# The first attention unit searched in fp32 from padded projections, ahead of its bf16 parts

**Trace summary.** One profiled execution on the slowest core, in us unless ns is written; L12 is line 12 of the kernel. 1 busy time (PEld: TensorE's weight loads), 2 busy tenths in 40 slices (PEclk: granted clock), 3 DMA queues, 4 the chain that ended last, 5 costly groups with the idle time before them and its releaser, 6 DMA issues.

```text
span 288.3 us, 4353 instructions; the slowest of 8 cores (284.0 to 288.3 us)
## 1 busy us (share of the span) xinstructions
PE 264.1 (92%) x1586; PEld 100.4 (35%) x1586; DVE 209.0 (72%) x427; ACT 162.5 (56%) x317; POOL 55.9 (19%) x83
## 2 busy tenths in 40 slices
PE   7696953999999999999999999999999999999992
PEld 2234312554442323232232323232332423256461
DVE  3773681699899898888789889799998252536731
ACT  2144211545555777777676868677776777715600
POOL 9630012239058020012002003002030300002100
PEclk9898795799999999999999999999999999999957
DMA  6227354000002484310000001000001000000101
GB/s 147 53 67 195 113 166 119 0 3 4 0 4 65 100 239 149 113 40 2 2 1 2 5 2 38 2 0 1 2 6 39 4 0 0 0 2 0 55 28 39
DMA packets 8613, 13.01 MB, mean 45 GB/s; under 512 B 3512, under 2 KB 5432, under 8 KB 8260
## 3 DMA queue, kind: packets, MB, share of 16 engines
q1 hardware_dynamic: 8584, 12.65, 15.7%
HBM read 9.30 MB, written 3.19 MB: 43 GB/s over the span
## 4 chain that ended last, share of the span: by engine, by line
PE 78%; DVE 7%; DMA 7%; SPq 5%; issue 1%; ACT 0%
PE ps L746 22%; PE ps L703 21%; PE ps L721 18%; PE ps L661 5%; DVE hm L1241 4%; DMA q_scratch<-parts_all 3%; SPq L381 3%; DMA k_scratch<-parts_all 2%; PE ps L807 2%; PE ps L627 2%; DVE xn L1081 1%; PE ps L638 1%; PE ps L594 1%; PE ps L561 1%; PE ps L620 1%; SPq L360 1%
## 5 line engine op out<-in xcount | busy, mean ns | idle before, releaser
L1241 DVE TENSOR_REDUCE hm<-ps 128x1 f32<-128x512 f32 x256 | 159.7, 682 | 32.6 <-PE ps L721 32.2
L958 ACT ACTIVATE probs<-ps 128x512 f32<-128x512 f32 x256 | 135.1, 599 | 61.3 <-PE ps L703 61.3
L703 PE MATMUL ps<-Qs,Ks 111*128 111x512 bf16 (+1 forms) x352 | 95.7, 329 | 7.8 <-DMA Qs<-mparts 7.6
L721 PE MATMUL ps<-Ks,Qs 108*128 108x512 bf16 x256 | 97.5, 394 | 5.5 <-DVE hm L1241 2.6
L746 PE MATMUL ps<-probs,V 128*32 128x512 f32 (+1 forms) x704 | 71.6, 487 | 0.0
L703 PEld LDWEIGHTS ps<-Qs,Ks 111*128 111x128 bf16 x352 | 31.2, 101 | 71.2 <-ACT probs L958 39.6
L721 PEld LDWEIGHTS ps<-Ks,Qs 108*128 108x128 bf16 x256 | 25.0, 100 | 40.2 <-DVE hm L1241 24.1
L1362 POOL TENSOR_TENSOR mparts<-mts,ones 16x128 bf16<-16x128 f32 (+1 forms) x22 | 8.6, 390 | 151.3 <-ACT mts L897 139.4
L746 PEld LDWEIGHTS ps<-probs,V 128*32 128x32 f32 x704 | 14.3, 108 | 28.4 <-ACT probs L958 22.8
L555 PE MATMUL ps<-warm 128*128 128x512 bf16 x51 | 14.7, 418 | 1.6 <-DVE tables L1306 1.6
L1131 DVE TENSOR_SCALAR parts_all<-ps,b_sb 128x512 f32<-128x512 f32 x6 | 4.5, 750 | 9.8 <-PE ps L627 9.8
(11 more groups left out here) (119 smaller groups left out, 171.5 us busy)
## 6 DMA issues: line engine op xcount, KB each, us to landing
Qs<-q_scratch SPq DMA_DIRECT2D x21, 144.0 KB
Ks<-k_scratch SPq DMA_DIRECT2D x3, 864.0 KB
q_scratch<-parts_all SPq DMA_DIRECT2D x24, 48.0 KB
Ks<-k_scratch SPq DMA_DIRECT2D x2, 432.0 KB
k_scratch<-parts_all SPq DMA_DIRECT2D x3, 288.0 KB, 7.7
X<-in_x SPq DMA_DIRECT2D x4, 192.0 KB, 3.7
den<-r_scratch SPq DMA_DIRECT2D x3, 256.0 KB
out<-res SPq DMA_DIRECT2D x3, 192.0 KB, 2.3
```

The lines of the kernel that those rows point to most:

```text
L703: mm = pe.matmul(ps[:, bank, n * queries:(n + 1) * queries], Ks[0:ROWS, b, g, j, kt * P:(kt + 1) * P], Qs[0:ROWS, b, half, g, j, tile * P: ...
L721: pe.matmul(ps[:, MXB + m % ROT, :], Qs[0:PAIRS, b, half, g, h, qt * P:(qt + 1) * P], Ks[0:PAIRS, b, g, h, kh * HALF:(kh + 1) * HALF], sta ...
L958: nc.scalar.activation(probs[:, a % 2, j, :], ps[:, SCORE_BANKS[HG * a + j], :], ACT.Exp, scale=SCALE).then_inc(exp_done, 1)
L1241: nc.vector.tensor_reduce(hm[u % 2][:, h, qt, kh:kh + 1], ps[:, MXB + n % ROT, :], AX.X, ALU.max).then_inc(max_done, 1)
```

**Old kernel.**

| | us |
|---|---|
| time, median of 3 runs | 291.32 (290.08 to 291.79) |
| the profiled execution's own time | 290.13 |
| its span, slowest core | 288.3 |
| spans of the 8 cores | 284.0 to 288.3 |
| TensorE busy | 264.1 (92% of the span) |
| VectorE busy | 209.0 (72%) |
| ScalarE busy | 162.5 (56%) |
| GpSimd busy | 55.9 (19%) |

**Reference program.**

```python
x = x + attention(group_norm(x))          # x is 16 x 96 x 32 x 32, N = 1024 tokens
x = x + mixture(group_norm(x))            # 4 experts, top 2, hidden size 96

def attention(x):                         # 8 heads of 12 channels
    q, k, v = heads(x @ w_qkv.T)
    attn = softmax(q @ k.T * 12 ** -0.5)  # over 1024 keys
    return (attn @ v) @ w_proj.T + b_proj
```

**Modification.** Unit 0 is now searched before its parts exist. Its q (first 512 columns) and k are projected in fp32 into four row groups of 12 rows at partitions 0, 32, 64 and 96, one for each head. With k0 and k1 the two halves of the keys, the maximum over both is max(s1 + relu(s0 - s1)): TensorE makes q.(k0 - k1) and q.k1, ScalarE the relu of the first, VectorE adds and reduces in one instruction. Unit 0 then has one set of maxima like the others, the slots begin at 8, and every attention step is 11 slots behind its search. The DRAM layouts, the order of the stores and loads, the queue of two weight loads, the engine of one half of the normalising and the place of the second image's projections change with it.

```diff
-START = 5
-FIRST_SHARES = (1,) * QT
-MAXIMA = tuple((0, sum(FIRST_SHARES[:i]), n, sum(FIRST_SHARES[:i]) * UNIT // QT)
-               for i, n in enumerate(FIRST_SHARES)) + tuple((u, 0, QT, UNIT * u) for u in range(1, NUNITS))
+SHARED = HG * QT
+MAXIMA = tuple((u, 0, QT, UNIT * u) for u in range(NUNITS))
+PAD_BANKS = (SC, SC + 1, SC + 2)
+PIECE_BANKS = (MXB + 2, ACC, ACC, ACC)
+SECOND = {UNIT: (0,), UNIT + 1: (1,), UNIT + 2: (2, 3)}
...
 def attended(slot):
-    if slot >= UNIT + LEAD:
-        return slot - LEAD
-    return {START + a * (UNIT + LEAD - START) // UNIT: a for a in range(UNIT)}.get(slot)
+    return slot - LEAD if slot >= LEAD else None
...
+        q0, k1, kd = on[0], den[0], den[1]
+        raise_by = probs[:].rearrange("p t h n -> p (t h) n")
...
# SyncE
+                for k in range(PARTS):
+                    load_k(0, 1, k)
+                sp.wait_ge(first_parts, len(K_PIECES) + 1)
+                store_q_part(0, 0, 2)
                 load_q(0, 0, 1)
+                for k in range(PARTS):
+                    load_k(0, 0, k)
+                load_q(0, 0, 0)
...
# TensorE
+                def project_pad(qk, half, i):
+                    pe.wait_ge(w_qk, 16)
+                    pe.wait_ge(xn_first[half], 1)
+                    for j in range(HG):
+                        mm = pe.matmul(ps[VW * j:VW * j + D, PAD_BANKS[i], :], wqk_sb[:, qk, j:GROUP:HG],
+                                       xn[:, 0, half * HALF:(half + 1) * HALF], start=True, stop=True)
+                    mm.then_inc(pad_mm, 1)
...
+                def difference(n):
...
+                    wait(pe, raised_by, n - ROT + 1)
+                    pe.matmul(ps[:, SC + n % ROT, :], q0[VW * j:VW * j + D, qt * P:(qt + 1) * P],
+                              kd[VW * j:VW * j + D, :], start=True, stop=True).then_inc(differ, 1)
+                def score_half(n):
...
+                    wait(pe, max_done, n - ROT + 1)
+                    pe.matmul(ps[:, MXB + n % ROT, :], q0[VW * j:VW * j + D, qt * P:(qt + 1) * P],
+                              k1[VW * j:VW * j + D, :], start=True, stop=True).then_inc(mx_ready, 1)
...
+                project_pad(0, 0, 0)
+                project_pad(1, 1, 1)
                 do_jobs(FIRST_MEANS + 2)
+                project_pad(1, 0, 2)
                 do_jobs(FIRST_MEANS + 3)
+                for i in K_PIECES:
+                    project_first(i)
+                for n in range(SHARED + 2):
+                    if n == 5:
+                        project_first(2)
+                    if n == 10:
+                        project_first(3)
+                    if n == 13:
+                        pe.wait_ge(w_in, W_ALL)
+                        do_jobs(UNIT - 2)
+                    if n < SHARED:
+                        difference(n)
+                    if n >= 2:
+                        score_half(n - 2)
+                do_jobs(UNIT - 1)
-                for slot in range(SLOTS):
+                for slot in range(UNIT, SLOTS):
...
# ScalarE
+                def raise_(n):
+                    act.wait_ge(differ, n + 1)
+                    wait(act, max_done, n - 2 * HG + 1)
+                    nc.scalar.activation(raise_by[:, n % (2 * HG)], ps[:, SC + n % ROT, :], ACT.Relu).then_inc(raised_by, 1)
+                act.wait_ge(gn_out, 1)
+                nc.scalar.activation(xn[:, 0, HALF:N], X[:, 0, HALF:N], ACT.Identity, bias=bi[:, 0:1],
+                                     scale=sc[:, 0:1]).then_inc(xn_first[1], 1)
...
# VectorE
+                def largest(n):
+                    qt, j = divmod(n, HG)
+                    dve.wait_ge(raised_by, n + 1)
+                    dve.wait_ge(mx_ready, n + 1)
+                    tile_ = raise_by[:, n % (2 * HG)]
+                    nc.vector.tensor_tensor_reduce(out=tile_, in0=ps[:, MXB + n % ROT, :], in1=tile_, scale=1.0,
+                                                   scalar=LEAST, op0=ALU.add, op1=ALU.max,
+                                                   accum_out=hm[0][:, j, qt, 0:1]).then_inc(max_done, 1)
...
-                for half in range(HALVES):
-                    normalise(0, half).then_inc(xn_first, 1)
...
+                normalise(0, 0).then_inc(xn_first[0], 1)
                 image_stats(1)
...
+                for qt in range(QT):
+                    for j in range(HG):
+                        largest(HG * qt + j)
+                    if qt < len(Q_PIECES):
+                        first_rest_of(Q_PIECES[qt])
...
# GpSimd
-                for i in POOL_PIECES:
+                for i, (which, half) in enumerate(PIECES):
...
+                    if i in K_PIECES:
+                        pool.wait_ge(first_mid, i + 1)
+                    else:
+                        pool.wait_ge(first_rest, i + 1)
+                        nc.gpsimd.tensor_tensor(parts[:, which, 1, cols], rest[:, i],
+                                                ones[0:C, 0:1].broadcast_to([C, HALF]), ALU.mult).then_inc(first_mid_p, 1)
...
+            for half in range(HALVES):
+                pool.wait_ge(xn_first[half], 1)
             for i in range(OWN):
                 nc.gpsimd.memset(V[i][:], 0.0).then_inc(v_zero, 1)
```

More of the change, by code:

```diff
@@ L51 @@
 EPS = 1e-5
+LEAST = -3.0e38
 DURING_SEARCH = OWN
@@ L109, in tile_before @@
         return before[-1], None
-    searched = [m for m in range(HG * ALL) if MXB + m % ROT == SCORE_BANKS[i]]
-    return None, searched[-1] if searched else None
+    last = [m for m in range(searched(ALL)) if MXB + m % ROT == SCORE_BANKS[i]]
+    return None, last[-1] if last else None
 def acc_slot(hh):
@@ L156, in misc_jobs @@
     for i in range(2):
[L157 to L158 removed]
+        put(UNIT - 2 + i, "v", 0, i)
+        put(UNIT + 1 + i, "v", 1, i)
     for hh in range(OWN * HALVES - 1):
@@ L290, in attention_mixture_kernel @@
         queue_next = nc.dram_tensor("queue_next", (OTHERS - OWN, C, N), F32).ap()
-        w_first, w_in = [fixed(f"w_first{i}") for i in range(2)], fixed("w_in")
+        w_mean, w_qk, w_in = fixed("w_mean"), fixed("w_qk"), fixed("w_in")
         key_ones, v_zero, set_up, chain_s = fixed("key_ones"), fixed("v_zero"), fixed("set_up"), fixed("chain_s")
@@ L351, in _ @@
         def _(sp):
[L352 to L362, removed]
@@ L365, in load_k @@
[L365 to L373, removed]
@@ L375, in load_q, with store_k, store_q_part @@
[L375 to L379, removed]
+            def store_k(b, k):
+                sp.dma_start(k_dram[b, k].rearrange("g d (h n) -> (g d h) n", n=N), parts[:, 1, k]).then_inc(
+                    k_out[b][k], 16)
+            def store_q_part(b, half, k):
+                sp.dma_start(q_dram[b, half, k].rearrange("g d (h n) -> (g d h) n", n=HALF),
+                             parts[:, 0, k, half * HALF:(half + 1) * HALF]).then_inc(q_out[b][half], 16)
@@ new lines, in store_q, with load_k @@
+            def store_q(b, half):
+                sp.dma_start(q_dram[b, half].rearrange("k g d (h n) -> (g d h) k n", n=HALF),
+                             parts[:, 0, :, half * HALF:(half + 1) * HALF]).then_inc(q_out[b][half], 16)
+            def load_k(b, g, k):
+                sp.wait_ge(k_out[b][k], 16)
+                sp.dma_start(Ks[k * PARTS * D:(k + 1) * PARTS * D, b, g].rearrange("p h n -> p (h n)"),
+                             k_dram[b, k, g].unsqueeze(1).broadcast_to([D, PARTS, HG * N])).then_inc(k_in[b][g], 16)
@@ L380, in load_q @@
+            def load_q(b, half, g):
+                sp.wait_ge(q_out[b][half], q_stored(b, half))
                 for c in range(PARTS):
-                    sp.dma_start(Qs[c * PARTS * D:(c + 1) * PARTS * D, b, half, g, heads].rearrange("p h n -> p (h n)"),
-                                 q_dram[b, half, g, :, first:first + n]).then_inc(
-                                     qk_more if pair else q_in[b][half][g], 16)
+                    sp.dma_start(Qs[c * PARTS * D:(c + 1) * PARTS * D, b, half, g].rearrange("p h n -> p (h n)"),
+                                 q_dram[b, half, :, g].rearrange("k d n -> d k n")).then_inc(q_in[b][half][g], 16)
@@ L408, in run_pass @@
             def run_pass():
[L410 to L422, removed]
-                sp.wait_ge(key_ones, 1)
[L424 to L430, removed]
+                sp.wait_ge(first_hi, len(K_PIECES))
+                store_k(0, 0)
+                sp.wait_ge(first_mid, len(K_PIECES))
+                store_k(0, 1)
+                sp.wait_ge(first_hi, len(K_PIECES) + 1)
+                store_q_part(0, 0, 0)
+                sp.wait_ge(first_parts, len(K_PIECES))
+                store_k(0, 2)
+                sp.wait_ge(first_mid_p, 1)
+                store_q_part(0, 0, 1)
+                sp.wait_ge(key_ones, 1)
+                for k in range(PARTS):
+                    load_k(0, 1, k)
+                sp.wait_ge(first_parts, len(K_PIECES) + 1)
+                store_q_part(0, 0, 2)
                 load_q(0, 0, 1)
+                for k in range(PARTS):
```

(135 more changed lines are left out.)

73 lines of the change are left out of this document (31 added, 42 removed).

**After the run.** Run time went down by 3.9%.

The changed kernel takes 278.9 us (median of 4 runs, 278.1 to 279.34) against 290.7 us for the kernel before in the same runs; the ratio is 0.9607, with a 95% interval of 0.9566 to 0.9648. The median span of the eight cores in the profiled executions goes from 286.15 to 274.6 us. The prediction was 271.5 us, within 264 to 283 us: the kernel is faster, but by 11.8 us and not by 20.

What follows compares the result with a forecast made beforehand. Preparing unit 0 bounds the start, later TensorE at 2.93 us a slot. Attention at 41 us plus 27 us for 9.3 steps gives 68 us instead of 90; 22 us less about 2 gives 271.5 us, range 264 to 283.

Steps and rivals of the forecast that it cites:

- Padded projections at 9.5 us, search begun by about 15 to 17 us: Kernel start: normalising in two halves on two engines saves about 2 us; projections at 9.5 us, first pass about 17 us.
- The shared search goes at VectorE's pace, 16 passes of 0.75 us, and ends at 31 us: Unit 0's search: 16 VectorE passes replace 32 reductions, about 14 us with four small passes; last pass at 31 us.
- the strongest way to a slower kernel: Shared search: small fp32 matmuls not overlapping or at low clock, late loads, attention about 64 us: 293 us; slower, chance 0.04.
- Slots 8 to 10 hide the loads and the maxima, so attention starts at 41 us: Before attention: 12 reductions, 8.4 us, cover unit 0's loads and maxima; attention starts at about 41 us, before at 48.23.
- From the start of attention 9.3 steps take 27 us: After attention starts: 9.3 steps at 2.93 us a slot, four search tiles each, unit 0's attention uncut: 27 us.
- The sum: Whole kernel: the state reached at 90 us before comes at 68 us, 22 us gained, about 2 us deducted: 271.5 us.
- 2 us taken off: Deduction from the gain for GpSimd contention and waits between the three engines sharing the search: about 2 us.
- the end of slot 20: Kernel before at about 90 us: 133 attention score matmuls done, eight steps and a little over one more.
- What the gain was credited to: Start of the kernel: 16 VectorE passes for 32 reductions of 0.70 us, and unit 0's attention no longer cut up.

Runs made afterwards that it cites:

- experiment 3: Changed kernel with two unused bf16 matmuls of 128 x 128 x 512 before every second difference matmul of the shared search, 16 in all: 283.31 us, ratio 0.9766.
- experiment 7: Kernel before with the uniform schedule alone, attention 11 slots behind its search, matmuls uncut, unit 0 still searched from bf16 parts: 279.04 us, ratio 0.9614.

**Why the prediction was right in direction and too large in size.**

The kernel became faster, from 290.7 to 278.9 us, because of one part of the change: every attention step is now 11 slots behind its search (a slot is four search tiles and at most one attention step). In the kernel before, attention began in slot 5, behind the placing of a first share of unit 0's maxima; TensorE, whose program has this step ahead of the rest of the search, stood still for 7.6 us before it, up to 48.2 us, and VectorE, waiting for search tiles, for 7.3 us, with 236 of 256 search tiles still to do. The first maxima had been ready since 37.1 us, but their transfers stood until 44.68 us behind a store and six loads of SyncE. The old schedule then had 22 slots between the start of attention and the first copy of the accumulator, which took 65.6 us; with 11 slots of distance there are 16, and they took 48.7 us: about 3 us a slot on average in both, 17 us less for the six slots, of which a start 7 us later takes a part back. Put alone into the kernel before, this schedule gave 279.04 us and a first copy at 103.95 us, the same as the whole change. The early fp32 search as built gave nothing on top of it. That the time lies within the forecast range is in part luck: attention was to start 7 us earlier than before and started 7 us later, and only the shorter stretch after it paid for that.

- *Padded projections at 9.5 us, search begun by about 15 to 17 us.* Right: 9.57 and 14.8 us on the slowest core.
- *The shared search goes at VectorE's pace, 16 passes of 0.75 us, and ends at 31 us.* This is the step that failed. The pass was sized well, 0.69 us, but TensorE set the pace: its granted clock stood at 0.50 from 19 to 44 us, and the search ended at 40.3 us. At full clock four of the small fp32 matmuls took 1.08 us together, 0.54 us for each pass of VectorE, less than its 0.69 us; that VectorE would then have set the pace is an estimate from these two numbers, as no run kept the clock up without adding other matmuls. At half clock they took 2.0 us, 1.0 us a pass. With bf16 operands the search ended some 8 to 9 us earlier (in this kernel a 108-row bf16 matmul of 512 columns took 0.22 us at full clock, a 96-row fp32 one 0.86 us). The forecast named the low clock, or row groups that do not overlap, as the strongest way to a slower kernel with attention at 64 us; its sum had no term for either. The row groups did overlap: 1.08 us for four, where four 96-row fp32 matmuls take 4 x 0.86 us, is 3.2 times. On the slowest core TensorE was busy in 5.00 of 5.00 us at a clock of 0.50, with matmuls that read 12 rows, so that being busy by the profile did not keep the clock up.
- *Slots 8 to 10 hide the loads and the maxima, so attention starts at 41 us.* Wrong by a further wait. From the end of the search to the start of attention 10 us were allowed, and 16.1 us passed on the slowest core: 1.95 us of V matmuls, 10.2 us for the slots and 3.9 us empty. In that last stretch the three transfers that place the maxima still stood on SyncE's queue, behind the store and six loads of the second half of q, and went out at 53.05 us, 6.5 us after their data were ready. With them put first the kernel took 275.74 us. With bf16 operands as well, which round the maxima, it took 268.85 us in a single execution: the two steps together are more than the 7 us by which the forecast time was too low.
- *From the start of attention 9.3 steps take 27 us.* Right: after the first steps each slot takes 2.85 us in the trace.
- *The sum.* It set the gain at 22 us, before 2 us taken off, by comparing one state, 9.3 attention steps done, at 68 and at 90 us. (It called this the end of slot 20; 133 score matmuls, 128 for eight steps and 5 more, put it at the beginning of that slot, which does not change the sum.) With attention starting at 55.5 us and not at 41, 14.5 of them are gone; two unforeseen terms gave some back. The old kernel also lost 2.5 us between that state and the first copy (23.9 us, where the 7.5 slots left would take 21.4 us at 2.85 us), and the changed kernel's end lies 1.7 us nearer to its first copy (170.6 against 172.3 us, from the medians of the cores). The three terms leave 11.7 us; the spans differ by 11.6.
- *What the gain was credited to.* The text gave weight both to the work taken off VectorE and to unit 0's attention no longer being cut up. Neither counts for much alone: 24 reductions shortened in the kernel before gave 288.53 us (ratio 0.9957), and the cut matmuls put back into the changed kernel gave 279.5 us.

Left open is why the six slots without an attention step did not lower the average, so that 22 slots with 16 steps took 65.6 us, and how much of the gain the kernel before would have had from the transfers of its first maxima put ahead on SyncE's queue. On one core the chain of waits has 7.7 us of VectorE, and search, V and score matmuls that the new schedule has before the start, but shortening VectorE's part moved the stretch by only 1.8 us. Open too is the 1.7 us at the end: on core 5 the span runs on for 6.2 us after VectorE's last instruction before and 3.8 us after, with 7 against 3 packets on the q14 instruction queue over the last 8 and 6 us, which suggests the loading of instructions but was not tested.

**What to carry to other kernels.**

When a pipeline starts, look for the engine whose program has a wait for the new stage ahead of work of the old stage: here TensorE stood still for 7.6 us at it, and a start 7 us later, with the same distance for every unit, was worth 11 us. Ask also what that wait is for: here it was itself a place on a queue. Test a change of many parts by its simplest part alone before crediting the clever one. An expected overlap has to be priced at the low clock as well as at the high one (here 2.0 and 1.08 us for the same four matmuls), and a short transfer that releases the next stage should stand on its queue ahead of long ones that are needed later.

**What the runs showed of the hardware.**

- On the slowest core of the changed kernel TensorE's granted clock stood at 0.50 from 19 to 44 us though the profile has the engine busy for 25.00 of these 25 us, with fp32 matmuls reading 12 rows, and with 96-row fp32 matmuls (about 2 us each group) among them. It was 0.72 from 45 to 46 us and 1.00 from 46 to 52 us, in slots 8 to 10. What made it fall was not shown. With 16 bf16 matmuls of 128 x 128 x 512 among those of the search (experiment 3) it stood at 1.00 up to 30 us and at 0.82 to 1.00 from 30 to 35 us on five of eight cores, and at 0.61 to 0.65 from 20 to 25 us and 0.50 from 25 to 40 us on the other three. In experiment 7, which has no matmuls of 12 rows in its search, it stood at 0.50 from 47 to 59 us on the slowest core, with TensorE busy for 4.92 of 5, 5.00 of 5 and 2.00 of 2 us.
- The kernel of experiment 3 thus ran the same instructions some 10 us apart from core to core of one chip: the last half score started at 35.1 to 36.9 us on the five cores and at 44.3 to 47.2 us on the three.
- Four fp32 matmuls of 12 rows and 512 columns, in four row groups, started within 0.02 us of each other and took 1.08 us together at a clock of 1.00 and 2.0 us at 0.50 (experiment 3, cores 0 and 2).
- In the changed kernel an empty stretch ahead of attention was paid for twice on six cores: after 2.4 to 3.9 us of it the clock showed 0.50 over 2 us or more soon after attention had started. On the slowest core, with 3.9 us, it stood at 0.53 from 57 to 63 us, and bf16 matmuls of 512 columns took 0.43 us each and not 0.22. On the two cores with 2.0 us it stayed at 1.00.
